# Memory attention: one layer norm in place of two in a row, and split products in place of native ones for q, k and v

## The chip, the core and the metric

The program runs on one core of a Trainium2 chip. The metric is the device time of one execution in microseconds (us); 2867.9 us is the median of three runs (2865.06 to 2869.18). The engines are TensorE (PE, its weight loads PEld), VectorE (DVE), ScalarE (ACT), GpSimd (POOL) and SyncE (SP).

## The reference

The input x has 4 batches of 1024 tokens of 128 features, in float32. Five layers follow, each on a normed x and added back: memory attention, a mixture of experts, a second mixture, a band attention, and the second mixture once more. Only the first layer matters here:

```
x = x + _L0_attn_ref(_layernorm(x), w_qkv, w_out, ln_g, ln_b, mem_beta)      # _layernorm: eps 1e-5, no gain

def _reference_tuple_inner(x, w_qkv, w_out, ln_g, ln_b, mem_beta):           # its x is normed already
    xn = (x - mu) / sqrt(var + 1e-05) * ln_g + ln_b                          # and is normed a second time
    q, k, v = split(xn @ w_qkv, 3)                                           # 16 heads of 64
    qr, kr = rope(q, pos), rope(k, pos)
    # 32 segments of 32 tokens, one after the other, with a running memory (64 x 64) per head
    scores = qr kr^T * 64 ** -0.5, masked;  sdpa = softmax(scores) v
    mem_out = elu1(q) mem / (elu1(q) z + 1e-6)
    out = beta * mem_out + (1 - beta) * sdpa
    prev_v = elu1(k) mem / (elu1(k) z);  mem += elu1(k)^T (v - prev_v);  z += sum(elu1(k))
    return out @ w_out
```

## The kernel before

X lies in on-chip memory as 32 tiles of 128 rows, each the same 32 tokens of the four batches. The memory attention stage (`memory_attention_stage`) takes the tiles one after the other, since the memory runs on from tile to tile. Each engine has its own program (`tile(w)`), and the order of the work is written out by hand in it; semaphores tie the engines together. `in_tiles` unrolls tile 0 and the last two tiles and loops over those between.

The work is staged: while tile w is answered ("back"), the projections of tile w+1 are made ("front"), and the norm of tile w+2.

TensorE's order for a tile is: recall with phi(k) (`recall_k`), turn phi(k), recall with phi(q) in two halves, and between these halves and the two halves of the additions to the memory (`additions`) the fills of q and k of the next tile; then `answers`, `fill_v`, `project`, `scores` of the next tile and `turn_x` of the one after. A fill (`fill`, L1386) makes 512 of the 1024 outputs of q or k as four products of 128 weight columns (m_w_qkv, or m_w_rot for the rotation's other half) with the 128 columns of the turned x (m_xnT). So a tile has eight fills. `fill_v` (L1413) makes v as two products with 512 moving columns each. All these operands are float32, and each such product is two instructions in the trace.

VectorE goes through the softmax's first half, `back_u`, the softmax's second half, `back_o` (L1716 to L1724, outputs m_o), the sine parts of q, the memory's sums (L1730), and between these the norm of tile w+2: `norm_1` (statistics), `norm_2` (m_xn, and the statistics of the result), `norm_3` (m_xn again). GpSimd gives each norm's variance and its power (`rstd_of`, L1590 and L1592), and rotates q and k (`rope`): a product with the cosines (L1598) and a sum with VectorE's sine part (L1601). GpSimd's order is q, the two norms, k. ScalarE copies the raw q and k (L1536), makes their elu parts, copies v and writes m_xnT with gain and offset (L1529).

Other stages of the kernel hold operands in split parts already: a float32r tile "hi", and one "lo" with what the rounding left, and three products hi·hi, hi·lo and lo·hi (L1052 to L1054 with 512 moving columns, L1124 to L1126 with 256).

Of the kernel before, what the change touches and what calls it, by code (L numbers as in the profile page):

```python
# [16 lines left out]
P = 128  # L17
# [1306 lines left out]
def memory_attention_stage(nc, K, io):  # L1324
# [5 lines left out]
    with ExitStack() as ctx:  # L1330
        sb = lambda name, shape, dt=F32: ctx.enter_context(nc.sbuf_tensor(f"m_{name}", shape, dt))
        w_qkv = sb("w_qkv", [P, 3 * INNER])
        w_rot = sb("w_rot", [P, 2 * INNER])
# [6 lines left out]
        stats, mv = sb("stats", [P, 2, 6]), sb("mv", [P, 2, 2])  # L1340
        var, rstd = sb("var", [P, 2]), sb("rstd", [P, 2])
        xn1, xn2 = sb("xn1", [P, D]), sb("xn2", [P, D])
        xnT = sb("xnT", [P, P])
        raw = [sb(f"raw_{n}", [P, PAIRS, P]) for n in "qk"]
# [15 lines left out]
        s = stage_sems(nc, ctx, "m", "loaded emptied set_up passed ln_stats ln_mv ln_var ln_rstd xn1_ready xn2_ready xnT_full xnT_ready "  # L1360
# [21 lines left out]
        def _(pe):  # L1382
            def fill(bank, weights, column, full):

                for k in range(4):
                    last = nc.tensor.matmul(front_ps[bank][:, k * P:(k + 1) * P], weights[:, column + k * P:column + (k + 1) * P], xnT[:, :],  # L1386
                                            start=(k == 0), stop=True, skip_group_check=True)
                last.then_inc(full, 1)

            def turn_x(f):  # L1390
                pe.wait_ge(s.xn2_ready, f + 1)
                wait(pe, s.v_copied, at(f, 2, -1))
                nc.tensor.transpose(front_ps[0][:, 0:P], xn2[:, :], c.ident[:, :]).then_inc(s.xnT_full, 1)

            def fill_q(f, half):
                if half == 0:
                    pe.wait_ge(s.xnT_ready, f + 1)
                wait(pe, s.phik_copied, at(f, 2, half - 1))
                fill(2 * half, w_qkv, 512 * half, s.q_full)
                wait(pe, s.scores_read, f)  # L1400
                fill(2 * half + 1, w_rot, 512 * half, s.q_full)

            def fill_k(f, half):
                pe.wait_ge(s.q_copied, at(f, 2, half + 1))
                fill(2 * half, w_qkv, INNER + 512 * half, s.k_full)
                pe.wait_ge(s.rot_done, at(f, 4, half + 1))
                fill(2 * half + 1, w_rot, INNER + 512 * half, s.k_full)

            def fill_v(f):
                for half in range(2):  # L1410
                    column = 2 * INNER + 512 * half
                    pe.wait_ge(s.k_copied, at(f, 2, half + 1))
                    nc.tensor.matmul(front_ps[2 * half][:, :], xnT[:, :], w_qkv[:, column:column + 512], start=True, stop=True).then_inc(s.v_full, 1)  # L1413

            def turn_phi(w, more):
                if more:
                    pe.wait_ge(s.xnT_ready, w + 2)
# [96 lines left out]
            pe.wait_ge(s.set_up, 4)  # L1514
# [72 lines left out]
        def _(pool):  # L1587
            def rstd_of(f, m):
                pool.wait_ge(s.ln_mv, at(f, 2, m + 1))
                nc.gpsimd.tensor_tensor(var[:, m:m + 1], mv[:, m, 1:2], c.eps[:, 0:1], ALU.add).then_inc(s.ln_var, 1)  # L1590
                pool.wait_ge(s.ln_var, at(f, 2, m + 1))
                nc.gpsimd.tensor_tensor(rstd[:, m:m + 1], var[:, m:m + 1], c.minus_half[:, 0:1], ALU.pow).then_inc(s.ln_rstd, 1)  # L1592
# [10 lines left out]
            def tile(w):  # L1603
# [4 lines left out]
                if norm:  # L1608
                    rstd_of(w + 2, 0)
                    rstd_of(w + 2, 1)  # L1610
# [3 lines left out]
            for f in range(2):  # L1614
                rstd_of(f, 0)
                rstd_of(f, 1)
# [5 lines left out]
        def _(dve):  # L1622
            def stats_of(f, m, source):
                nc.vector.bn_stats(stats[:, m, :], source).then_inc(s.ln_stats, 1)
                wait_alone(dve, s.ln_stats, at(f, 2, m + 1), s.passed)
                nc.vector.bn_aggr(mv[:, m, :], stats[:, m, :]).then_inc(s.ln_mv, 1)

            def norm_1(f):
                stats_of(f, 0, X[:, f, :])

            def norm_2(f):
                dve.wait_ge(s.ln_rstd, at(f, 2, 1))
                nc.vector.tensor_scalar(xn1[:, :], X[:, f, :], mv[:, 0, 0:1], rstd[:, 0:1], ALU.subtract, ALU.mult).then_inc(s.xn1_ready, 1)
                wait_alone(dve, s.xn1_ready, f + 1, s.passed)
                stats_of(f, 1, xn1[:, :])

            def norm_3(f):
                dve.wait_ge(s.ln_rstd, at(f, 2, 2))
                wait(dve, s.xnT_full, f)
                nc.vector.tensor_scalar(xn2[:, :], xn1[:, :], mv[:, 1, 0:1], rstd[:, 1:2], ALU.subtract, ALU.mult).then_inc(s.xn2_ready, 1)  # L1640
# [95 lines left out]
            def tile(w):  # L1736
                more = not (isinstance(w, int) and w == TILES - 1)
                norm = more and not (isinstance(w, int) and w == TILES - 2)
                softmax_1(w)
                back_u(w, 0)  # L1740
# [15 lines left out]
                if norm:  # L1756
                    norm_3(w + 2)
# [9 lines left out]
            pairs = w_qkv[:, 0:2 * INNER].rearrange("p (i two) -> p i two", two=2)  # L1767
            turned_w = w_rot[:, :].rearrange("p (i two) -> p i two", two=2)
            nc.vector.tensor_scalar(turned_w[:, :, 0], pairs[:, :, 1], -1.0, None, ALU.mult).then_inc(s.set_up, 1)
            nc.vector.tensor_copy(turned_w[:, :, 1], pairs[:, :, 0]).then_inc(s.set_up, 1)  # L1770
            dve.wait_ge(s.set_up, 4)
# [1019 lines left out]
```

## Time and profile before

| | |
|---|---|
| profiled execution | 2867.9 us, its span 2866.1 us |
| median of the runs | 2867.9 us (the profiled execution is one of the three) |
| busy in the span | PE 2098.5 us, PEld 1686.1, DVE 2026.5, ACT 1419.8, POOL 1109.2 |
| memory attention | from 299 to about 1160 us of the span |
| within it, 346 to 1105 us | PE busy 682.24 of 759 us, DVE 588.01, ACT 316.83, POOL 383.25; granted clock 0.97 |

An engine's busy share is an average; what a change is worth is read from the waits in the stretch that it touches. A timeline row gives the start, the length from the first instruction's start to the last one's end, engine, line, operation, tiles written and read, shapes and count; in brackets stands the engine's idle time before it and what ended it.

### The profile page before, as it was taken

How to read it: one execution, taken by the hardware profiler on the slowest of the kernel's cores; microseconds unless marked ns; L12 is line 12 of the kernel's file. 1: busy time of each engine (PE TensorE's matmuls, PEld its weight loads, DVE VectorE, ACT ScalarE, POOL GpSimd, SP SyncE). 2: the span in 40 equal slices, each digit the busy share in tenths (PEclk: the TensorE clock that was granted, in tenths of full speed). 3: DMA queues.
4: the chain of work that ended last, by engine and by line, in shares of the span. 5: the costliest groups of instructions: out<-in, count | busy, mean ns of one | idle time of the engine just before them, and what ended most of it. 6: DMA issues, size and time to landing. Idle time of an engine off the chain costs nothing. (4 is left out here: it accounts for less than half of the span.)

```text
span 2866.1 us, 87521 instructions
## 1 busy us (share of the span) xinstructions
PE 2098.5 (73%) x35326; PEld 1686.1 (59%) x35326; DVE 2026.5 (71%) x4863; ACT 1419.8 (50%) x2385; POOL 1109.2 (39%) x937
## 2 busy tenths in 40 slices
PE   3787598899898998569588957656666545558894
PEld 2676477778777786458467955432222223336794
DVE  5787577777777777679774434789999967657443
ACT  1555234444444443347365522469988754436552
POOL 3656344554445543466555631000000131106563
PEclk7789699999999999579788975775566577768997
DMA  4132200000000000022322230000000000002224
GB/s 109 46 101 90 71 2 0 0 0 0 0 0 0 0 0 2 19 76 86 120 83 87 76 96 3 0 0 0 1 0 0 0 1 1 0 22 81 88 76 113
DMA packets 95267, 104.01 MB, mean 36 GB/s; under 512 B 18936, under 2 KB 81000, under 8 KB 94464
## 3 DMA queue, kind: packets, MB, share of 16 engines
q1 hardware_dynamic: 74416, 64.12, 8.1%
q0 software_dynamic: 18176, 37.79, 3.9%
q8 instruction: 91, 1.49, 0.2%
q14 instruction: 72, 0.59, 0.1%
q10 hardware_dynamic: 2512, 0.02, 0.0%
HBM read 60.00 MB, written 46.20 MB: 37 GB/s over the span
## 5 line engine op out<-in xcount | busy, mean ns | idle before, releaser
L2484 POOL TENSOR_TENSOR bw_kT<-b_knT,b_head_of 128x768 f32<-128x768 f32 x40 | 58.5, 1495 | 646.6 <-SPq L2307 489.8
L2281 DVE CUSTOM_DVE_ANT_0 be_logs<-be_joint,be_logs 128x1024 f32<-128x1024 f32 x256 | 293.3, 1221 | 7.6 <-ACT be_logs L2254 7.6
L2254 ACT ACTIVATE be_logs<-be_joint,b_tiny 128x1024 f32<-128x1024 f32 x256 | 281.2, 1118 | 9.8 <-PE be_joint L2224 3.4
L2224 PE MATMUL be_joint<-be_partsT_k,be_partsT_q 64*128 64x512 f32 x512 | 193.7, 761 | 95.2 <-DVE be_sums L2281 91.7
L405 POOL DMA_INDIRECT d_pairs<-s_y_tile,s_x_tiles x156 | 178.8, 1146 | 119.6 <-DVE s_y_tile L1293 95.1
L1598 POOL TENSOR_TENSOR m_roped_q<-m_raw_q,m_cos 128x1024 f32<-128x1024 f32 x32 | 75.9, 2372 | 351.0 <-ACT m_raw_q L1536 351.0
L2224 PEld LDWEIGHTS be_joint<-be_partsT_k,be_partsT_q 64*128 64x128 f32 x512 | 71.4, 275 | 216.4 <-DVE be_sums L2281 212.0
L405 POOL DMA_INDIRECT d_pairs<-g_y_tile,g_x_tiles x156 | 154.0, 987 | 98.0 <-ACT g_y_tile L828 73.3
L332 POOL DMA_INDIRECT d_rows<-g_xn,g_slot x128 | 132.3, 1034 | 82.6 <-DVE g_slot L323 47.3
L332 POOL DMA_INDIRECT d_rows<-s_xn,s_slot x128 | 129.0, 1008 | 70.5 <-issue 37.4
L1293 DVE TENSOR_SCALAR s_y_tile<-s_ps_y,s_x_tiles 128x128 f32<-128x128 f32 x156 | 47.5, 346 | 148.7 <-PE s_ps_y L1142 148.7
L1142 PE MATMUL s_ps_y<-s_down,s_a_tile 128*128 x1248 | 151.7, 275 | 0.0
L1386 PE MATMUL m_front<-m_xnT,m_w_qkv 128*128 128x128 f32 x1024 | 150.3, 290 | 0.5 <-ACT m_xnT L1529 0.5
L1142 PEld LDWEIGHTS s_ps_y<-s_down,s_a_tile 128*128 128x128 f32 x1248 | 145.8, 191 | 0.0
L1212 ACT ACTIVATE s_a_tile<-s_ps_h,s_tile_bias 128x256 f32<-128x256 f32 x312 | 122.7, 475 | 33.0 <-PE s_ps_h L1126 33.0
L1386 PE MATMUL m_front<-m_xnT,m_w_rot 128*128 128x128 f32 x1024 | 136.5, 277 | 0.0
L1386 PEld LDWEIGHTS m_front<-m_xnT,m_w_qkv 128*128 128x128 f32 x1024 | 126.1, 194 | 11.0 <-ACT m_xnT L1529 0.8
L1386 PEld LDWEIGHTS m_front<-m_xnT,m_w_rot 128*128 128x128 f32 x1024 | 126.0, 194 | 0.0
L2351 PE MATMUL bw_exp<-ident,bw_expd 128*96 128x128 f32 x256 | 42.9, 324 | 105.1 <-DVE bw_expd L2509 105.1
L1601 POOL TENSOR_TENSOR m_roped_k<-m_roped_k,m_turned_k 128x1024 f32<-128x1024 f32 x32 | 104.5, 3264 | 4.8 <-POOL m_roped_k L1598 4.6
L1536 ACT COPY m_raw_q<-m_front 128x512 f32<-128x512 f32 x64 | 37.5, 586 | 137.7 <-PE m_front L1386 137.7
L1730 DVE TENSOR_TENSOR m_mem<-m_mem,m_back 128x1040 f32<-128x1040 f32 x64 | 78.9, 1233 | 34.6 <-PE m_back L1463 34.6
(466 smaller groups left out, 6442.7 us busy)
## 6 DMA issues: line engine op xcount, KB each, us to landing
g_x_tiles<-d_rows SPq DMA_DIRECT2D x78, 132.0 KB, 2.1
s_x_tiles<-d_rows SPq DMA_DIRECT2D x78, 132.0 KB, 2.1
d_rows<-d_rows SPq DMA_DIRECT2D x32, 132.0 KB
g_shared<-d_pairs SPq DMA_DIRECT2D x8, 512.0 KB, 7.3
g_xn<-d_pairs SPq DMA_DIRECT2D x8, 512.0 KB, 7.5
s_up_raw<-L_ffn_We SPq DMA_DIRECT2D x16, 256.0 KB, 5.5
s_down<-L_ffn_We SPq DMA_DIRECT2D x16, 256.0 KB, 6.0
s_up_raw<-d_pairs SPq DMA_DIRECT2D x8, 512.0 KB, 8.3
```

Source lines behind the costliest of these rows:

```text
L332: nc.gpsimd.indirect_dma_start(out=self.rows[:, :], out_offset=bass.IndirectOffsetOnAxis(ap=r.slot[:, j, m * GROUP + t:m * GROUP + t + 1], ...
L405: nc.gpsimd.indirect_dma_start(out=pairs[:, :], out_offset=bass.IndirectOffsetOnAxis(ap=x_tile[i % LOADS_AHEAD][:, h, D:D + 1].bitcast(U32 ...
L1142: last = nc.tensor.matmul(y, a_tile[b][:, k, h * P:(h + 1) * P], down[:, bass.ds(experts[i], 1), k * D:(k + 1) * D], start=False, stop=(k ...
L1212: nc.scalar.activation(a_tile[b][:, k, :], ps_h[2 * b + k // 2][:, (k % 2) * SLOT_ROWS:(k % 2 + 1) * SLOT_ROWS], ACT.Silu, bias=tile_bias[ ...
L1386: last = nc.tensor.matmul(front_ps[bank][:, k * P:(k + 1) * P], weights[:, column + k * P:column + (k + 1) * P], xnT[:, :], start=(k == 0) ...
L1598: nc.gpsimd.tensor_tensor(roped[k][:, :, :], raw[k][:, :, :], wide(cos).broadcast_to([P, PAIRS, P]), ALU.mult).then_inc(s.cos_done, 1)
L1601: nc.gpsimd.tensor_tensor(roped[k][:, :, :], roped[k][:, :, :], turned[k][:, :, :], ALU.add).then_inc(s.rope_done, 1)
L1730: nc.vector.tensor_tensor(part, part, back_ps[:, :, 0:4 * AUG].rearrange("p b (c e) -> p b c e", e=AUG), ALU.add).then_inc(s.mem_done, 1)
L2224: last = nc.tensor.matmul(joint_ps[k % DEPTH][:, a, :], partsT[0][rows, b, i * P:(i + 1) * P], partsT[1][rows, b, half * 512:(half + 1) * ...
L2254: nc.scalar.activation(logs[k % DEPTH][:, :, :], joint_ps[k % DEPTH][:, :, :], ACT.Ln, bias=A.tiny[:, :]).then_inc(s.log_ready, 1)
L2281: nc.vector.tensor_tensor_reduce(out=flat, in0=joint_ps[k % DEPTH][:, :, :].rearrange("p a j -> p (a j)"), in1=flat, scale=1.0, scalar=0.0 ...
L2484: last = nc.gpsimd.tensor_tensor(kT[:, h, :, :], A.knT[:, bass.ds(j * GROUP, KEYS), :], A.head_of[:, h:h + 1].unsqueeze(2).broadcast_to([P ...
```

## The change

The two norms become one, whose variance is worked out from the first statistics: var·(1 + eps) + eps² on GpSimd, then the power −1/2, then one product on VectorE. The weights of q, k and v are split once ahead of the tiles into a float32r part and the rest (3072 columns), and the rotated weights are made for both parts (2 x 2048 columns). Of each tile, ScalarE writes the turned x twice (float32, and rounded to float32r as x_high), and VectorE subtracts the two (`low_x`). Each product of q, k and v becomes three: high·x_high, high·x_low, low·x_high. The rest stays.

```diff
             def fill(bank, weights, column, full):
+                high, low = weights
                 for k in range(4):
-                    last = nc.tensor.matmul(front_ps[bank][:, k * P:(k + 1) * P], weights[:, column + k * P:column + (k + 1) * P], xnT[:, :],
-                                            start=(k == 0), stop=True, skip_group_check=True)
+                    out = front_ps[bank][:, k * P:(k + 1) * P]
+                    part = slice(column + k * P, column + (k + 1) * P)
+                    nc.tensor.matmul(out, high[:, part], x_high[:, :], start=(k == 0), stop=False, skip_group_check=True)
+                    nc.tensor.matmul(out, high[:, part], x_low[:, :], start=False, stop=False, skip_group_check=True)
+                    last = nc.tensor.matmul(out, low[:, part], x_high[:, :], start=False, stop=True, skip_group_check=True)
                 last.then_inc(full, 1)
...
-                    nc.tensor.matmul(front_ps[2 * half][:, :], xnT[:, :], w_qkv[:, column:column + 512], start=True, stop=True).then_inc(s.v_full, 1)
+                    nc.tensor.matmul(front_ps[2 * half][:, :], x_high[:, :], w_high[:, part], start=True, stop=False)
+                    nc.tensor.matmul(front_ps[2 * half][:, :], x_high[:, :], w_low[:, part], start=False, stop=False)
+                    nc.tensor.matmul(front_ps[2 * half][:, :], x_low[:, :], w_high[:, part], start=False, stop=True).then_inc(s.v_full, 1)
...
                 act.wait_ge(s.xnT_full, f + 1)
+                wait(act, s.x_low_ready, f)
                 nc.scalar.activation(xnT[:, :], front_ps[0][:, 0:P], ACT.Identity, bias=ln_b[:, :], scale=ln_g[:, :]).then_inc(s.xnT_ready, 1)
+                wait(act, s.v_full, at(f, 2, 0))
+                nc.scalar.activation(x_high[:, :], front_ps[0][:, 0:P], ACT.Identity, bias=ln_b[:, :], scale=ln_g[:, :]).then_inc(s.x_high_ready, 1)
...
-            def rstd_of(f, m):
-                pool.wait_ge(s.ln_mv, at(f, 2, m + 1))
-                nc.gpsimd.tensor_tensor(var[:, m:m + 1], mv[:, m, 1:2], c.eps[:, 0:1], ALU.add).then_inc(s.ln_var, 1)
...
+            def rstd_of(f):
+
+                wait_alone(pool, s.ln_mv, f + 1, s.passed)
+                nc.gpsimd.tensor_scalar(var[:, :], mv[:, 1:2], 1.0 + LN_EPS, LN_EPS * LN_EPS, ALU.mult, ALU.add).then_inc(s.ln_var, 1)
...
-            def norm_3(f):
-                dve.wait_ge(s.ln_rstd, at(f, 2, 2))
...
+            def low_x(f):
+                dve.wait_ge(s.xnT_ready, f + 1)
+                dve.wait_ge(s.x_high_ready, f + 1)
+                nc.vector.tensor_tensor(x_low[:, :], xnT[:, :], x_high[:, :].bitcast(F32), ALU.subtract).then_inc(s.x_low_ready, 1)
...
                 softmax_1(w)
+                if more:
+                    low_x(w + 1)
                 back_u(w, 0)
...
-            nc.vector.tensor_scalar(turned_w[:, :, 0], pairs[:, :, 1], -1.0, None, ALU.mult).then_inc(s.set_up, 1)
-            nc.vector.tensor_copy(turned_w[:, :, 1], pairs[:, :, 0]).then_inc(s.set_up, 1)
...
+            nc.vector.tensor_copy(w_high[:, :], w_qkv[:, :]).then_inc(s.split_step, 1)
+            dve.wait_ge(s.split_step, 1)
+            nc.vector.tensor_tensor(w_low[:, :], w_qkv[:, :], w_high[:, :].bitcast(F32), ALU.subtract).then_inc(s.split_step, 1)
+            dve.wait_ge(s.split_step, 2)
+            for kept, swapped in ((w_high, rot_high), (w_low, rot_low)):
+                nc.vector.tensor_scalar(by_pair(swapped)[:, :, 0], by_pair(kept)[:, :, 1].bitcast(F32), -1.0, None, ALU.mult).then_inc(s.split_step, 1)
+                nc.vector.tensor_copy(by_pair(swapped)[:, :, 1], by_pair(kept)[:, :, 0].bitcast(F32)).then_inc(s.split_step, 1)
```

GpSimd in a tile with a norm, from the rotation of q to that of k (the name left of the arrow is written, those right of it are read), before:

```order
L1598 TENSOR_TENSOR m_roped_q<-m_raw_q,m_cos 128x1024
L1601 TENSOR_TENSOR m_roped_q<-m_roped_q,m_turned_q 128x1024
L1590 TENSOR_TENSOR m_var<-m_mv,eps 128x1
L1592 TENSOR_TENSOR m_rstd<-m_var,minus_half 128x1
L1590 TENSOR_TENSOR m_var<-m_mv,eps 128x1
L1592 TENSOR_TENSOR m_rstd<-m_var,minus_half 128x1
L1598 TENSOR_TENSOR m_roped_k<-m_raw_k,m_cos 128x1024
L1601 TENSOR_TENSOR m_roped_k<-m_roped_k,m_turned_k 128x1024
```

And in the changed kernel:

```order
L1611 TENSOR_TENSOR m_roped_q<-m_raw_q,m_cos 128x1024
L1614 TENSOR_TENSOR m_roped_q<-m_roped_q,m_turned_q 128x1024
L1602 TENSOR_SCALAR m_var<-m_mv 128x1
L1605 TENSOR_TENSOR m_rstd<-m_var,minus_half 128x1
L1611 TENSOR_TENSOR m_roped_k<-m_raw_k,m_cos 128x1024
L1614 TENSOR_TENSOR m_roped_k<-m_roped_k,m_turned_k 128x1024
```

The second pair of variance and power is gone; the rotation of k stands behind one pair.

VectorE, from the scores (m_scores) to the first correction of v (m_u), which TensorE's recall with phi(q) waits for; before:

```order
L1665 SCALAR_TENSOR_TENSOR m_scores<-m_front,m_causal 128x8x32 x2
L1670 TENSOR_REDUCE m_smax<-m_scores 128x16
L1672 TENSOR_TENSOR m_scores<-m_scores,m_smax 128x512
L1703 RECIPROCAL m_rden<-m_back 128x8
L1705 TENSOR_TENSOR m_held<-m_back,m_rden 128x512
L1708 TENSOR_TENSOR m_u<-m_v,m_held 128x2x4x64
```

And in the changed kernel:

```order
L1672 SCALAR_TENSOR_TENSOR m_scores<-m_front,m_causal 128x8x32 x2
L1677 TENSOR_REDUCE m_smax<-m_scores 128x16
L1679 TENSOR_TENSOR m_scores<-m_scores,m_smax 128x512
L1647 TENSOR_TENSOR m_x_low<-m_xnT,m_x_high 128x128
L1710 RECIPROCAL m_rden<-m_back 128x8
L1712 TENSOR_TENSOR m_held<-m_back,m_rden 128x512
L1715 TENSOR_TENSOR m_u<-m_v,m_held 128x2x4x64
```

The low part of the next tile's x now stands ahead of the first correction of v.

## Rows read from the trace of the kernel before

**Rows 1.** Windows of two tiles: stretch, length, busy of PE PEld DVE ACT POOL, clock, DMA.

```profile
746.94:772.36 25.42, 22.39 (x797) 19.84 (x798) 19.90 (x36) 10.67 (x15) 12.78 (x8) 1.00 0.00 0
772.36:798.28 25.92, 24.01 (x797) 20.39 (x797) 19.61 (x35) 10.63 (x15) 12.79 (x8) 0.93 0.00 0
```

**Rows 2.** Timeline of PE over one tile (start, length, engine, line, operation, count [idle]).

```profile
746.94 1.28 PE L1428 MATMUL m_front<-m_roped_k,m_roped_q 64*32 64x32 f32 x128 [1.12 <-POOL m_roped_k L1601]
...
754.05 1.06 PE L1386 MATMUL m_front<-m_xnT,m_w_rot 128*128 128x128 f32 x8
...
758.50 0.90 PE L1463 MATMUL m_back<-m_u,m_phi_k 32*64 32x65 f32 x64 [0.61 <-issue]
...
764.14 1.99 PE L1473 MATMUL m_back<-ident,m_o 32*128 32x32 f32 x64
...
767.47 1.98 PE L1413 MATMUL m_front<-m_w_qkv,m_xnT 128*128 128x512 f32 x4
769.29 1.95 PE L1486 MATMUL m_back<-m_w_out,m_oT 128*128 128x128 f32 x16
772.36 0.85 PE L1428 MATMUL m_front<-m_roped_k,m_roped_q 64*32 64x32 f32 x77 [1.12 <-POOL m_roped_k L1601]
```

**Rows 3.** Timeline of all engines, the way of k in the tile at 721.51.

```profile
737.93 0.59 ACT L1536 COPY m_raw_k<-m_front 128x512 f32<-128x512 f32 x1 [2.19 <-PE m_front L1386]
...
739.20 1.21 POOL L1590 TENSOR_TENSOR m_var<-m_mv,eps 128x1 f32<-128x1 f32 x1 [1.26 <-DVE m_mv L1626]
...
741.01 2.37 POOL L1598 TENSOR_TENSOR m_roped_k<-m_raw_k,m_cos 128x1024 f32<-128x1024 f32 x1
...
743.53 3.26 POOL L1601 TENSOR_TENSOR m_roped_k<-m_roped_k,m_turned_k 128x1024 f32<-128x1024 f32 x1 [0.16 <-POOL m_roped_k L1598]
```

**Rows 4.** Timeline of PE, the scores on both sides of a tile without norm.

```profile
1105.32 1.28 PE L1428 MATMUL m_front<-m_roped_k,m_roped_q 64*32 64x32 f32 x128 [1.11 <-POOL m_roped_k L1601]
...
1129.59 0.61 PE L1428 MATMUL m_front<-m_roped_k,m_roped_q 64*32 64x32 f32 x47
```

**Rows 5.** Timeline of PE, the product for v in the tile at 772.36.

```profile
792.89 3.68 PE L1413 MATMUL m_front<-m_w_qkv,m_xnT 128*128 128x512 f32 x4
```

**Rows 6.** Timeline of PE in a later stage: split products of 256 and 512 columns.

```profile
2621.61 0.40 PE L1053 MATMUL s_ps_h<-s_x_hi,s_up 128*128 128x512 f32 x1
...
2622.54 0.39 PE L1054 MATMUL s_ps_h<-s_x_lo,s_up 128*128 128x512 f32 x1
...
2821.16 0.28 PE L1125 MATMUL s_ps_h<-s_x_hi,s_up_tile 128*128 128x256 f32 x1
...
2822.46 0.28 PE L1135 MATMUL s_ps_y<-s_down_bias,d_ones_r 128*128 x1
```

**Rows 7.** By line: instructions with ns min/median/max, first and last start, forms.

```profile
L1386 PE MATMUL m_front<-m_xnT,m_w_rot x1024: 275/275/421, 317.7 to 1122.4; 128*128 128x128 f32 x171
L1386 PEld LDWEIGHTS m_front<-m_xnT,m_w_rot x1024: 192/192/333, 317.5 to 1122.2; 128*128 128x128 f32 x171
L1126 PEld LDWEIGHTS s_ps_h<-s_x_lo,s_up_tile x312: 187/188/330, 1546.6 to 2825.6; 128*128 128x128 f32 x156
L1886 PE MATMUL bp_n_ps<-b_ones,bp_squares x128: 250/352/373, 1733.4 to 1801.7; 128*128 128x1 f32 x128
```

**Rows 8.** Timeline of PE in a later stage: products with one moving column.

```profile
1733.40 1.83 PE L1886 MATMUL bp_n_ps<-b_ones,bp_squares 128*128 128x1 f32 x15 [1.20 <-ACT bp_squares L1913]
```

**Rows 9.** DVE: by line, and the timeline of the first tile's norm.

```profile
L1734 DVE TENSOR_TENSOR X<-X,m_back x32: 286/289/289, 361.8 to 1158.8; 128x128 f32 x29, 128x128 f32<-128x128 f32 x3
L1278 DVE CAST s_up_tile<-s_up x78: 682/683/730, 1534.4 to 2822.0; 128x1024 fp32r x78
L397 DVE TENSOR_TENSOR X<-X,g_xn x8: 1224/1225/1226, 287.6 to 1424.5; 128x1024 f32<-128x1024 f32 x8
...
312.30 0.35 DVE L1633 TENSOR_SCALAR m_xn<-X,m_mv,m_rstd 128x128 f32<-128x128 f32 x1 [0.96 <-POOL m_rstd L1592]
...
314.36 0.35 DVE L1640 TENSOR_SCALAR m_xn<-m_xn,m_mv,m_rstd 128x128 f32<-128x128 f32 x1 [0.94 <-POOL m_rstd L1592]
```

More of the change, by code:

```diff
@@ L1398, in fill_q @@
                 wait(pe, s.phik_copied, at(f, 2, half - 1))
-                fill(2 * half, w_qkv, 512 * half, s.q_full)
+                fill(2 * half, (w_high, w_low), 512 * half, s.q_full)
                 wait(pe, s.scores_read, f)
-                fill(2 * half + 1, w_rot, 512 * half, s.q_full)
+                fill(2 * half + 1, (rot_high, rot_low), 512 * half, s.q_full)
             def fill_k(f, half):
                 pe.wait_ge(s.q_copied, at(f, 2, half + 1))
-                fill(2 * half, w_qkv, INNER + 512 * half, s.k_full)
+                fill(2 * half, (w_high, w_low), INNER + 512 * half, s.k_full)
@@ L1406, in fill_k @@
                 pe.wait_ge(s.rot_done, at(f, 4, half + 1))
-                fill(2 * half + 1, w_rot, INNER + 512 * half, s.k_full)
+                fill(2 * half + 1, (rot_high, rot_low), INNER + 512 * half, s.k_full)
             def fill_v(f):
                 for half in range(2):
-                    column = 2 * INNER + 512 * half
+                    part = slice(2 * INNER + 512 * half, 2 * INNER + 512 * (half + 1))
                     pe.wait_ge(s.k_copied, at(f, 2, half + 1))
-                    nc.tensor.matmul(front_ps[2 * half][:, :], xnT[:, :], w_qkv[:, column:column + 512], start=True, stop=True).then_inc(s.v_full, 1)
+                    nc.tensor.matmul(front_ps[2 * half][:, :], x_high[:, :], w_high[:, part], start=True, stop=False)
+                    nc.tensor.matmul(front_ps[2 * half][:, :], x_high[:, :], w_low[:, part], start=False, stop=False)
+                    nc.tensor.matmul(front_ps[2 * half][:, :], x_low[:, :], w_high[:, part], start=False, stop=True).then_inc(s.v_full, 1)
@@ L1512, in tile @@
                     turn_x(w + 2)
-            pe.wait_ge(s.set_up, 4)
+            pe.wait_ge(s.split_step, 6)
             turn_x(0)
@@ L1587, in _ @@
         def _(pool):
[L1588 to L1592 removed]
+            def rstd_of(f):
+                wait_alone(pool, s.ln_mv, f + 1, s.passed)
+                nc.gpsimd.tensor_scalar(var[:, :], mv[:, 1:2], 1.0 + LN_EPS, LN_EPS * LN_EPS, ALU.mult, ALU.add).then_inc(s.ln_var, 1)
+                pool.wait_ge(s.ln_var, f + 1)
+                wait(pool, s.xn_ready, f)
+                nc.gpsimd.tensor_tensor(rstd[:, :], var[:, :], c.minus_half[:, 0:1], ALU.pow).then_inc(s.ln_rstd, 1)
             def rope(f, k):
@@ L1766, in _ @@
             dve.wait_ge(s.loaded, 16 * (LOADS - 1))
-            pairs = w_qkv[:, 0:2 * INNER].rearrange("p (i two) -> p i two", two=2)
-            turned_w = w_rot[:, :].rearrange("p (i two) -> p i two", two=2)
-            nc.vector.tensor_scalar(turned_w[:, :, 0], pairs[:, :, 1], -1.0, None, ALU.mult).then_inc(s.set_up, 1)
-            nc.vector.tensor_copy(turned_w[:, :, 1], pairs[:, :, 0]).then_inc(s.set_up, 1)
-            dve.wait_ge(s.set_up, 4)
+            by_pair = lambda w: w[:, 0:2 * INNER].rearrange("p (i two) -> p i two", two=2)
+            nc.vector.tensor_copy(w_high[:, :], w_qkv[:, :]).then_inc(s.split_step, 1)
[5 more added lines that the diff above has]
+                nc.vector.tensor_copy(by_pair(swapped)[:, :, 1], by_pair(kept)[:, :, 0].bitcast(F32)).then_inc(s.split_step, 1)
+            dve.wait_ge(s.set_up, 2)
             nc.vector.reciprocal(over_beta[:, :], beta[:, :])
@@ L1776, in _ @@
                 norm_2(f)
-                norm_3(f)
+            low_x(0)
             front_rope(0, 0)
```

43 lines of the change are left out of this document (18 added, 25 removed).

## The prediction

> **What bounds the kernel now.** I read the page first: where the memory-attention stage lies and how busy each engine is in it. Only this stage changes (about 299 to 1160 us of the span); 32 tiles run in it. Then I read the timeline of TensorE over one tile, from one group of score products to the next, and asked at each group what ended the idle time before it. A steady tile takes 25.42 us (746.94 to 772.36), and TensorE is busy for 22.39 us of it at the full granted clock, 1.00 [rows 1, 2]. TensorE stands still for the results of others at two places that the change touches: 0.61 us before the additions to the memory (they wait for the outputs o that VectorE scales) and 1.12 us before the scores, which wait for GpSimd's rotated k [rows 2].
>
> Why GpSimd is late: the copied k is there at 737.93 + 0.59 = 738.52, but GpSimd takes it up only at 741.01. Between them stands the second norm's variance, for which GpSimd waits 1.26 us on VectorE and then works 1.21 us, and its power. From there 2.37 + 3.26 us of rotation end at 746.8, and the scores start at 746.94 [rows 2, 3]. A tile without a norm for a later tile shows the same stage with this hold gone: 24.27 us (1105.32 to 1129.59), with no wait before its scores [rows 4].
>
> One more thing has to be seen before adding up: in some tiles the 512-column product for v runs at half the rate. In the tile at 772.36 its four instructions fill 3.68 us instead of 1.98, the tile's granted clock is 0.93 instead of 1.00 and its time 25.92 us, and the scores then follow the projection without a wait [rows 1, 2, 5]. The clock fell to the lower level (1.2 GHz) behind the small products of the answers. Counting tile starts in the timeline, 9 of the 28 steady tiles are of this kind and 19 of the other; the first two and the last with a successor (24.27 us) stand apart.
>
> **The change, part by part.** *Projections of q and k.* Eight fills per tile, each of 4 outputs of 128 columns. Now every output is one native product, which the trace shows as two instructions: 8 instructions in a fill, one every (1.06 − 0.275) / 7 = 0.112 us [rows 2, 7]. After: three single-part products, so 12 in a fill; per tile 32 × 3 = 96 instead of 64. What one costs at 128 columns is the step on which all depends, and no row shows it: every split product in the trace has at least 256 columns. At 256 columns it takes 1.30 / 11 = 0.118 us, at 512 columns 0.93 / 4 = 0.232 us [rows 6]. A line through these two would give 0.061 us at 128 columns; that is the low end. But each product also loads 128 columns of weights. These loads last as long for split parts (188 ns) as for native ones (192 ns), so the load of split parts isn't a shorter one [rows 7]. What a stream of such loads costs when almost nothing is multiplied is seen where one column moves per product: 15 in 1.83 us, the last 0.25 us long, so 1.58 / 14 = 0.113 us [rows 7, 8]. The high end is that a short split product costs as much as a whole native one, 0.224 us. I take 0.112 us, by the nearest row: the loads set the pace, as they already do now or nearly so. Then the fills grow by 32 × 0.112 = 3.58 us per tile.
>
> The Trainium skill ("TensorE: Matmul & The Clock Gate", Back-to-back issue gap) says that a stream of pairs of load and product sustains about 81 ns a product at 128 columns. That speaks for less; the pairs with one moving column above took 0.113 us. By the page's figure the 96 products would take 7.8 us, 0.6 us more than the 64 now, and the time would come out near 2857 us.
>
> *Product for v.* Per tile 4 instructions in 1.82 us now (767.47 to 769.29 [rows 2]); after, 6 split ones of 512 columns at 0.232 us and the same 0.1 us of change-over: 1.49 us, so −0.33 us. In the 9 tiles with v at half rate both about double: 1.82 + 1.70 = 3.52 us against some 2.85 us, −0.7 us.
>
> *The low part of x.* VectorE gets one subtraction of 128 x 128 between the softmax's first half and the answers' first step, which runs without a gap now; the same shape takes 0.29 us [rows 9]. The first read of q waits for that chain, so +0.28 us per tile. ScalarE's second activation costs nothing, since it lies in idle time between the first one and the softmax; with that cover gone it would cost less than the 0.59 us that ScalarE takes for a copy of four times the columns [rows 3].
>
> *One norm instead of two.* It takes a wait of GpSimd (1.26 us), two of its operations and three of VectorE's from each tile. VectorE's lie in its slack. GpSimd's hold on k goes: from the last fill of raw k to the rotated k it then needs 0.8 (the copy and the ways to and from it) + 2.4 + 0.2 + 3.3 = 6.7 us [rows 3], while TensorE needs 1.4 (one more fill) + 3.33 (answers, 764.14 to 767.47) + 1.49 + 2.0 (projection) = 8.2 us to come to the scores [rows 2]. So the 1.12 us go, and TensorE's own work is late next. Likewise the 0.61 us before the additions go, since the four fills of q, dearer by 1.8 us together, stand ahead of them, while VectorE comes only 0.28 us later.
>
> *Sum per tile.* +3.58 − 0.33 + 0.28 − 0.61 − 1.12 = +1.80 us in each of the 19 tiles, 34 us. In the 9 tiles with v at half rate there is no wait at the scores to give back: +3.58 − 0.7 + 0.28 − 0.61 = +2.55 us, 23 us. The three others have little idle time too: 3 us each, 9 us.
>
> *Before the first tile.* VectorE casts 3072 columns (3 × 0.68 us), subtracts them (3 × 1.23 us) and turns four tables where it turned two (2 × 0.68 us more): +7.1 us, all ahead of the first fill. The second pass of the norm there goes, 314.36 − 312.30 = −2.1 us; the low part of x and the second activation bring some +1 us [rows 9]; and 12 more products before q is complete cost 1.3 us at the full and 2.7 us at the half clock, say 2. Together +8 us, an estimate.
>
> Sum: 34 + 23 + 9 + 8 = +74 us on the profiled execution's own 2867.9 us, which is also the median of the runs: 2942 us. I say **2940 us**. Moving the product's cost over its near rows, 0.109 to 0.118 us, moves this by −9 to +18 us; the other estimates by 15 us either way; so 2915 to 2970 us for this case.
>
> **The rivals.** *Faster: the weight load hides.* If a short split product costs only its columns, 0.061 us, the fills shrink by 0.33 us a pair of fills. The additions then wait for VectorE still, but the k fills, v and the wait at the scores give 0.66 + 0.33 + 1.12 − 0.28 = 1.8 us per tile back, 1.2 us in those with v at half rate: −45 us, some −3 us in the other three, +6 us at the start: 2826 us. It decides at 0.088 us per product, where the 74 us are eaten up. For it: the line through 256 and 512 columns. Against it: no stream of 128-column loads in the trace goes faster than 0.11 us a load, and the loads of split parts last as long as all others.
>
> *Much slower: a short split product costs two passes, or the clock halves in the fills.* At 0.224 us the tile grows by another 96 × 0.112 = 10.8 us, 31 times, 333 us: some 3275 us. It could come from the array (nothing shorter than 256 columns is seen), or from the clock, which falls behind the answers' small products now and might fall behind short split ones too. Against it: at 256 columns nothing is lost, and the clock holds in the fills and in the groups on both sides of them now. If the clock fell in only some fills, the time lies between, from 2970 us on.
>
> *The merged norm brings nothing*, since something else holds k: no, the tile without norm shows it going [rows 4]; and if it stayed, it would be hidden behind TensorE's 8.2 us anyway. No price.
>
> **How the numbers follow.** Chances: the forecast 0.74; the hidden load 0.08, faster but for a sliver; two passes or a half clock 0.18, of which 0.05 stay below 3010 us. A measurement of this kernel can tell about 0.2%, 5.7 us, from no change. Faster 0.08, no change 0.02, slower 0.90. The range 2868 to 3010 us holds the forecast's own, the upper sliver of the first rival and the mild cases of the second, 0.81.
>
> **What would show it.** In the timeline after: 12 products per fill, one every 0.11 us, a pair of fills 2.9 us long (now 1.98); no idle time of TensorE before the additions and before the scores; the wait of the first read of q longer by 0.3 us; GpSimd idle before k instead of waiting for a second variance; tiles of 27.2 us, some of 28.4 us. Fills of 1.7 us a pair show the first rival, of 5.5 us the second, with the granted clock saying which of its two causes. I am wrong if a product at 128 columns costs clearly less than 0.1 us or more than 0.13 us, or if the clock drops more often than now.

## The result and the profile after

The changed kernel takes 2993.4 us (median of ten runs, 2980.7 to 3144.6) against 2868.3 us before: 1.042 times as long (95% interval 1.040 to 1.044; by this ratio 2988 us), +120 us where +74 were forecast. Two of the ten, near 3140 us at a lower granted clock, and single runs of that kind further down are left out of every ratio here. The profiled execution takes 2980.7 us (span 2978.9), 112.8 us more than the one of before.

TensorE's timeline over one tile at full clock, some rows (start, length, engine, line, operation; in brackets idle time ahead and its end; of the scores in the last row the first 34 products):

```profile
477.06 0.85 PE L1445 MATMUL m_back<-m_mem,m_phi_qT 64*32 64x65 f32 x64 [1.02 <-DVE m_u L1715]
477.84 0.33 PE L1391 MATMUL m_front<-m_x_high,m_w_high 128*128 128x128 f32 x1
478.23 0.28 PE L1391 MATMUL m_front<-m_x_high,m_w_high 128*128 128x128 f32 x1
478.56 0.27 PE L1391 MATMUL m_front<-m_x_high,m_w_high 128*128 128x128 f32 x1
...
484.28 0.92 PE L1471 MATMUL m_back<-m_u,m_phi_k 32*64 32x65 f32 x64
...
491.62 1.99 PE L1481 MATMUL m_back<-ident,m_o 32*128 32x32 f32 x64
493.54 1.49 PE L1487 MATMUL m_back<-m_expsT,m_v 32*64 32x32 f32 x128
494.96 0.50 PE L1419 MATMUL m_front<-m_w_high,m_x_high 128*128 128x512 f32 x1
...
496.44 1.95 PE L1494 MATMUL m_back<-m_w_out,m_oT 128*128 128x128 f32 x16
498.32 0.46 PE L1436 MATMUL m_front<-m_roped_k,m_roped_q 64*32 64x32 f32 x34
```

From the second high·high product of a fill on, it is 0.33 to 0.34 us to the next (three products): a product steps by 0.112 us, from start to start. The additions (L1471) and the scores (L1436) wait for nothing; before they waited 0.61 and 1.12 us [rows 2]. v takes 496.44 − 494.96 = 1.48 us. This tile is as forecast, and a little better. The stretches say where the rest went (busy time of each engine, granted clock, DMA): the start from the first fill on, tiles 0 and 1, three of the 28 steady tiles, and all 28 and tile 1 together.

```profile
core 0: us, PE busy (x) PEld busy (x) DVE busy (x) ACT busy (x) POOL busy (x), PEclk, DMA share, GB/s
318.84:343.80 24.96, 23.41 (x103) 22.33 (x104) 6.69 (x6) 8.92 (x11) 10.31 (x4) 0.52 0.00 1
343.80:385.19 41.39, 39.03 (x831) 36.50 (x831) 17.74 (x33) 11.05 (x16) 11.04 (x6) 0.63 0.01 3
385.19:415.17 29.98, 28.33 (x833) 26.27 (x832) 18.50 (x34) 11.05 (x16) 11.35 (x6) 0.89 0.01 3
...
471.50:498.32 26.82, 25.32 (x833) 23.77 (x832) 18.50 (x34) 10.89 (x16) 11.37 (x6) 1.00 0.00 0
498.32:527.93 29.61, 28.11 (x833) 26.18 (x832) 18.50 (x34) 11.02 (x16) 11.34 (x6) 0.88 0.00 0
527.93:556.19 28.26, 26.77 (x833) 24.89 (x832) 18.50 (x34) 10.97 (x16) 11.33 (x6) 0.94 0.00 0
...
385.19:1210.43 825.24, 781.88 (x24100) 728.77 (x24100) 536.48 (x986) 318.48 (x464) 329.08 (x174) 0.93 0.00 0
```

The same stretches before: the start, tile 0, and the 28 steady tiles.

```profile
315.84:333.55 17.71, 12.08 (x69) 10.80 (x70) 8.32 (x10) 8.50 (x11) 12.22 (x7) 0.79 0.00 1
333.55:361.70 28.15, 27.04 (x798) 22.98 (x798) 19.90 (x35) 10.80 (x15) 12.77 (x8) 0.78 0.01 4
388.99:1105.32 716.33, 641.49 (x22317) 561.20 (x22317) 557.50 (x1009) 298.20 (x420) 357.88 (x224) 0.98 0.00 0
```

Before, 9 of 28 steady tiles lost time to the clock. Now 23 do: 14 take 28.0 to 28.3 us, 9 take 29.6, and only 5 are at 26.82. Inside the tile at 498.32 one sees where:

```profile
513.00:518.50 5.50, 5.50 (x109) 5.29 (x108) 3.46 (x7) 1.85 (x3) 3.74 (x4) 1.00 0.00 0
518.50:522.50 4.00, 4.00 (x194) 3.87 (x193) 2.84 (x3) 1.33 (x2) 3.84 (x2) 0.70 0.00 0
522.50:525.30 2.80, 2.80 (x12) 2.22 (x8) 0.00 (x0) 1.60 (x2) 1.39 (x1) 0.50 0.00 0
525.30:528.00 2.70, 2.70 (x28) 2.58 (x33) 0.00 (x0) 0.58 (x1) 0.00 (x0) 0.70 0.00 0
```

The fills of k run at 1.00; the clock falls to the lower level (1.2 GHz) within the answers (518.43 to 522.50), v runs at 0.50, and the clock is back in the projection.

At the start and in tile 0 it is the fills themselves that run at the lower level, with TensorE busy throughout (the start's fills; then those of tile 0):

```profile
318.84:340.00 21.16, 21.16 (x98) 21.06 (x99) 5.24 (x5) 7.75 (x9) 7.01 (x3) 0.50 0.00 1
...
352.00:380.00 28.00, 28.00 (x467) 27.06 (x471) 11.17 (x19) 6.36 (x8) 11.04 (x6) 0.52 0.01 3
```

| part | before | after | more | forecast |
|---|---|---|---|---|
| to the first scores | 333.55 | 343.80 | 10.3 | 8 |
| tile 0 | 28.15 | 41.39 | 13.2 | 3 |
| tile 1 | 27.29 | 29.97 | 2.7 | 3 |
| 28 steady tiles | 716.3 | 795.3 | 78.9 | 57 |
| last with a successor | 24.27 | 28.23 | 4.0 | 3 |
| all behind | 1736.5 | 1740.2 | 3.7 | 0 |

The steady tiles split in two: work at full clock, 28 × (26.82 − 25.42) = 39.2 us, and clock, 795.3 − 28 × 26.82 = 44.3 us against 716.3 − 28 × 25.42 = 4.6 before, so 39.7 us more. The last line lies in stages that the change leaves alone; in the runs below that part takes 1733.7 to 1743.6 us, so it isn't followed up.

### The profile page after: what moved, and what is told of

It is laid out like the page before. It is cut to its first block and busy times, and to the rows that moved or that the text cites. A ratio compares the mean times of both kernels' runs of the same rounds, so it can differ in the third digit from the quotient of the medians.

```text
span 2978.9 us, 89638 instructions
## 1 busy us (share of the span) xinstructions
PE 2242.2 (75%) x36414; PEld 1864.1 (63%) x36414; DVE 1987.9 (67%) x4803; ACT 1429.6 (48%) x2417; POOL 1064.9 (36%) x873
## 5 line engine op out<-in xcount | busy, mean ns | idle before, releaser
L1391 PE MATMUL m_front<-m_x_high,m_w_high 128*128 128x128 f32 x512 | 151.1, 295 | 1.6 <-DVE m_x_low L1647 1.6
L1393 PE MATMUL m_front<-m_x_high,m_rot_low 128*128 128x128 f32 x512 | 145.1, 283 | 0.0
L1392 PE MATMUL m_front<-m_x_low,m_rot_high 128*128 128x128 f32 x512 | 145.1, 283 | 0.0
L1391 PE MATMUL m_front<-m_x_high,m_rot_high 128*128 128x128 f32 x512 | 145.0, 283 | 0.0
L1393 PE MATMUL m_front<-m_x_high,m_w_low 128*128 128x128 f32 x512 | 144.6, 282 | 0.0
L1392 PE MATMUL m_front<-m_x_low,m_w_high 128*128 128x128 f32 x512 | 144.6, 282 | 0.0
L1741 DVE TENSOR_TENSOR X<-X,m_back 128x128 f32 (+1 forms) x32 | 9.2, 288 | 179.2 <-PE m_back L1494 179.2
```

What stands on the lines that cost most here:

```text
L1391: nc.tensor.matmul(out, high[:, part], x_high[:, :], start=(k == 0), stop=False, skip_group_check=True)
L1392: nc.tensor.matmul(out, high[:, part], x_low[:, :], start=False, stop=False, skip_group_check=True)
L1393: last = nc.tensor.matmul(out, low[:, part], x_high[:, :], start=False, stop=True, skip_group_check=True)
```

## Experiments

Two theories stood at the start. A: streams of short split products bring TensorE's clock down, or fail to bring it up. B: how often the clock falls behind the answers follows only from how the tile's length lines up. A was then parted into A1 (it is that a 128-column product multiplies in only part of its step) and A2 (it is the split form). The kernel before ran beside each of them, at 2867 to 2871 us.

**The merged norm alone.** One `rstd_of` and one pass instead of two, all products native.

> The kernel before with the merged norm alone: one statistics pass per tile, all projections native. A full-clock tile should be 25.42 - 1.12 = about 24.3 us, as the tile without a norm took (24.27), with no wait of TensorE before the scores. Theory A (the clock falls more often in the changed kernel because its fills are now streams of short split products): with native fills the share of tiles with v at half rate stays about a third (9 of 28 before), so about 19 tiles win 1.1 us, the prologue wins 2 us, and the time is 2840 to 2848 us. Theory B (how many tiles run v at half rate follows only from how the length of a tile lines up, whatever the products): the share may move either way, 2835 to 2870 us, and it would be seen in the granted clock of the steady tiles (0.97 before).

2838.5 us, 0.990 of before (0.988 to 0.991), just under A's numbers. Steady tiles:

```profile
437.41:461.65 24.24, 22.33 (x798) 19.83 (x797) 18.50 (x33) 10.65 (x15) 11.91 (x6) 1.00 0.00 0
485.90:511.84 25.94, 24.03 (x799) 20.43 (x798) 18.50 (x33) 10.65 (x15) 11.90 (x6) 0.93 0.00 0
```

A tile at full clock takes 24.25 us, as expected once GpSimd's hold on k is gone; 6 of 28 tiles lose to the clock. This half of the change is a gain of 1%, and this kernel beats both the one before and the changed one.

**The split alone** (two norms, all projections split).

> The changed kernel with two norms again, all projections split. The forecast said that the second norm would be hidden behind TensorE's longer fills: then no more than 10 us either side of the changed kernel's 2988 us, and no wait of TensorE before the scores. If the merged norm is what the changed kernel gains by (GpSimd is still late for k), it is some 1.1 us a tile dearer in the tiles at full clock, 3000 to 3025 us, and the scores wait for GpSimd. Under theory A the granted clock of the steady tiles stays at about 0.93, under theory B it can move with the tile's length.

2989.9 us, 1.041 (1.039 to 1.044). The scores do wait in a tile at full clock, which takes 27.49 us:

```profile
701.89 1.28 PE L1436 MATMUL m_front<-m_roped_k,m_roped_q 64*32 64x32 f32 x128 [0.59 <-POOL m_roped_k L1612]
```

So both expectations half missed: the second norm isn't hidden (0.67 us a tile), and the time is still the changed kernel's, since 11 of 28 tiles keep the clock here and 5 there. With equal fills another tile length goes with another mix, which fits that much of B.

**Only v split, x's low part on VectorE between the additions.**

```diff
                 back_mem(w, 0)
+                if more:
+                    low_x(w + 1)
```

> The merged norm, and only the product for v from split parts (six products of 512 columns); q and k native, the low part of x taken late, where VectorE has slack. Against the merged norm alone the tile should win the 0.33 us of v at full clock and 0.7 us where v runs at half rate: about 10 to 15 us less over the stage, while the prologue gets a cast and a subtraction of 1024 columns more (about 2 us): some 2830 us, if the fills stay at full clock. Theory A: the share of tiles with v at half rate stays as with native fills. Theory B: it moves with the tile's length, 2820 to 2860 us.

2870.5 us, 1.001 (0.999 to 1.002): 32 us worse than the merged norm alone, with 25.68 us a tile at full clock, where some 2830 us were expected. The clock isn't what costs it: 10 of 28 tiles have a mean of 0.93 or less, but the whole stretch of 28 is just 2 us longer than 28 tiles at full clock. VectorE's rows, and GpSimd's beside them:

```profile
890.32 2.08 DVE L1645 TENSOR_TENSOR m_x_low<-m_xnT,m_x_high 128x128 fp32r<-128x128 f32 x1
...
894.08 2.38 DVE L1640 TENSOR_SCALAR m_xn<-X,m_mv,m_rstd 128x128 f32 x1
```

```profile
889.89 2.36 POOL L1612 TENSOR_TENSOR m_roped_q<-m_roped_q,m_turned_q 128x1024 f32<-128x1024 f32 x1 [0.17 <-POOL m_roped_q L1609]
...
894.01 2.37 POOL L1609 TENSOR_TENSOR m_roped_k<-m_raw_k,m_cos 128x1024 f32<-128x1024 f32 x1
```

The subtraction (0.29 us for its shape [rows 9]) ends with GpSimd's sum (892.25), and the norm, pushed behind it, ends with GpSimd's next product (896.38) and takes 2.38 us, elsewhere 0.35 [rows 9]. The Trainium skill ("SBUF — State Buffer", SBUF: two separate sides) says that VectorE operations with two SBUF inputs and GpSimd's take turns at a shared pair of ports for the whole instruction; the subtraction's row agrees.

**The same with the subtraction on GpSimd**, at the head of its tile.

```diff
+                    low_x(w + 1)
                     rope(w + 1, 0)
```

> The kernel before with the merged norm and only v split, as run before, but x's low part is subtracted on GpSimd at the head of its tile, where it waits 11 us for q, instead of on VectorE between the two additions to the memory. Theory: the 2.0 us that the subtraction took on VectorE (0.29 us for the same shape elsewhere) was waiting for GpSimd's product with the cosines, and pushed the norm behind the next one; away from there the tile should be the merged norm's 24.25 us less 0.33 us for v, 23.9 us, and the time about 2830 us, some 40 us under the 2870 us with the subtraction on VectorE. Rival: v split in itself costs the 1.4 us a tile (its six products behind the answers, or ScalarE's second activation): about 2870 us again.

2838.5 us, 0.988 (0.986 to 0.991): the 32 us are back. So the place of the subtraction was the cause. A tile takes 24.10 us, not 23.9: GpSimd's 0.46 us now lengthen one step of VectorE's softmax, 0.86 us instead of 0.69:

```profile
658.49 0.46 POOL L1608 TENSOR_TENSOR m_x_low<-m_xnT,m_x_high 128x128 fp32r<-128x128 f32 x1 [2.99 <-ACT m_x_high L1538]
```

```profile
658.63 0.86 DVE L1679 TENSOR_TENSOR m_scores<-m_scores,m_smax 128x512 f32<-128x512 f32 x1
```

Against the merged norm alone it is a draw.

**v native in the changed kernel**, as two products of 512 columns.

> The changed kernel with v native again (q and k split). At full clock the tile should be 0.33 us longer than the changed kernel's 26.82, so 27.15; where v runs at half rate the native product costs about 0.8 us more than the split one (3.5 to 3.7 against 2.7 to 2.9). Theory A (short split products in the fills keep the clock down): as many tiles with v at half rate as in the changed kernel, about 22 of 28, so 2988 + 6 x 0.33 + 22 x 0.7 = about 3005 us, granted clock about 0.93. Theory B: the share changes with the tile's length; if it falls back to a third, about 2975 us.

3601.8 us (3520.7 to 3610.1), and neither theory's number. TensorE stops in each tile at the head of the loop's code (6.8 to 8.1 us in the 28 steady ones), and the instruction queue moves 344 packets in the execution instead of 92:

```profile
1072.92 0.32 PE L1399 MATMUL m_front<-ident,m_xn 128*128 128x128 f32 x1
1080.97 2.07 PE L1443 MATMUL m_back<-m_mem,m_phi_kT 64*32 64x65 f32 x128 [7.73 <-issue]
```

and in the queues of this one tile (packets, MB, share):

```profile
q8 instruction: 9, 0.15, 1.4%
```

The loop's instructions are fetched anew in each tile (9 packets); in this tile, as in 26 of the 28, the clock falls in the stop and all eight fills then run at 0.213 us a product. For v it decides nothing.

**v native in four products of 256 columns**, which gives the code another length.

> The changed kernel with v native again, as four products of 256 columns instead of two of 512, so that TensorE's code has another length: with two of 512 its instructions were fetched anew in every tile (some 9 instruction packets a tile, and a stop of 7.5 us in each), which hid what v does to the clock. If the fetching is gone: a tile at full clock should be 0.33 us longer than the changed kernel's 26.82 us, so 27.15. Theory C1 (v's split products are what lifts the clock again in the changed kernel's tiles; native ones of the same columns lift it too): the mix of tiles stays about the same, 2990 to 3010 us. Theory C2 (a tile without split v stays at half clock once it has fallen, as almost all tiles did with the two of 512): 1.6 times the tile, over 3300 us. If the fetching is still there, about 3600 us again.

3031.6 us, 1.053 (1.048 to 1.058), with 92 instruction packets. Between C1 and C2: tiles at full clock take 27.15 us to the hundredth, but six of the 32 lose the clock in the first fills of q and run on at half clock. Tile 0, a steady tile of each kind, and the stretches of the last from 533 us on:

```profile
344.62:372.96 28.34, 25.99 (x833) 24.24 (x833) 18.30 (x33) 11.05 (x16) 11.41 (x6) 1.00 0.02 4
...
475.70:502.86 27.16, 25.67 (x835) 24.15 (x834) 18.50 (x34) 10.98 (x16) 11.34 (x6) 1.00 0.00 0
...
530.01:570.64 40.63, 39.17 (x834) 36.76 (x833) 18.01 (x34) 11.01 (x16) 11.10 (x6) 0.62 0.00 0
...
533.00:536.00 3.00, 2.01 (x108) 1.71 (x94) 2.80 (x7) 1.66 (x3) 0.00 (x0) 1.00 0.00 0
536.00:560.00 24.00, 24.00 (x327) 23.03 (x319) 11.56 (x23) 6.34 (x8) 7.42 (x5) 0.54 0.00 0
560.00:566.00 6.00, 6.00 (x194) 5.78 (x195) 1.77 (x2) 0.51 (x2) 3.68 (x2) 0.50 0.00 0
566.00:570.60 4.60, 4.60 (x24) 3.96 (x22) 0.00 (x0) 1.69 (x3) 0.00 (x0) 0.72 0.00 0
```

The fills and the answers (536 to 566 us) don't bring the clock back; v and the projection do (last line), with native products as with split ones. Tile 0 (first line) has the changed kernel's split fills behind like pauses, and keeps 1.00 throughout: 28.34 us against 41.39. So split fills of 128 columns can hold a clock that is up, and whether tile 0 loses it hangs on more than its fills.

**Twice the columns.** As many products, x moved twice in each, so the multiplying doubles and the values of q and k are altered.

```diff
-                    nc.tensor.matmul(out, high[:, part], x_high[:, :], start=(k == 0), stop=False, skip_group_check=True)
...
+                    nc.tensor.matmul(out, high[:, part], twice(x_high), start=(k == 0), stop=False, skip_group_check=True)
```

Here `twice` reads the 128 columns two times in a row; the other two products are changed in the same way.

> The changed kernel with as many products and weight loads in the fills of q and k, but each moves 256 columns (x twice) instead of 128, so the multiplying is doubled; the values of q and k are altered by it. At 256 columns a product steps by 0.118 us instead of 0.112, so a tile at full clock should be 96 x 0.006 = 0.6 us longer: 27.4 us. Theory A1 (the clock stays low because a product of 128 columns multiplies only during a part of its step): the clock rises soon after the first fill as with native products, tile 0 takes about 28 instead of 41.4 us, the start is 10 us shorter, fewer tiles have v at half rate: about 2950 us, less than the changed kernel in spite of the doubled work. Theory A2 (it is the split form, whatever the length) and theory B (only how the tile's length lines up): start and tile 0 as in the changed kernel, 2988 + 28 x 0.6 = about 3005 us or more.

2934.5 us, 1.022 (1.020 to 1.024): more multiplying, yet some 55 us less time than the changed kernel (1.042 − 1.022 of 2868). A2 falls, and so does B as the only cause. Tile 0 takes 31.43 us, not the 28 of the expectation. The start:

```profile
318.92:323.50 4.58, 4.58 (x21) 4.58 (x22) 0.00 (x0) 0.59 (x1) 0.00 (x0) 0.50 0.00 0
323.50:328.00 4.50, 4.50 (x42) 4.50 (x41) 1.38 (x2) 2.50 (x3) 1.88 (x1) 1.00 0.02 4
```

A product steps by 0.213 us in the first line and by 0.113 in the second, as native ones did before (0.213 and 0.112). In the changed kernel the split ones of 128 columns step by 0.213 through all fills of the start, and in tile 0 from the second fill to the last.

**Padded with zeros**: the same 256 columns, half of them zeros, so that the values stay.

```diff
+                    wide_x = slice(P, 3 * P) if k < 3 else slice(0, 2 * P)
...
+                    nc.tensor.matmul(out, high[:, part], pad_high[:, wide_x], start=(k == 0), stop=False, skip_group_check=True)
```

In `pad_high` and `pad_low` x lies between 128 columns of zeros on either side.

> The changed kernel with the moving side of every split product in the fills of q and k padded with 128 columns of zeros: 256 moved columns per product as in the run with x twice, but the zeros add nothing to the neighbouring output, so the values stay those of the changed kernel. If the clock follows how long TensorE multiplies per product, whatever the numbers, this is the run with x twice again: full tile 27.26 us, tile 0 about 31 us, 2930 to 2940 us, some 55 us faster than the changed kernel with twice the columns. If it were the numbers themselves (multiplying zeros doesn't lift the clock), start and tile 0 stay at half clock: 2988 + 31 x 0.44 = about 3000 us.

2933.8 us, 1.023 (1.022 to 1.025). All 28 steady tiles keep the clock:

```profile
339.75:371.23 31.48, 30.36 (x832) 27.61 (x832) 18.24 (x33) 11.16 (x16) 11.38 (x6) 0.80 0.02 4
...
428.22:455.57 27.35, 25.86 (x832) 24.05 (x831) 18.42 (x34) 10.95 (x16) 11.31 (x6) 1.00 0.00 0
```

28 × 27.35 = 765.8 us, and they take 765.7. Padding costs 27.35 − 26.82 = 0.53 us a tile and takes away the 44.3 us of the clock; tile 0 wins 9.9 us. The Trainium skill ("TensorE: Matmul & The Clock Gate", HAM oscillation — how this bites in real kernels) advises, for a kernel with a thin side M whose clock falls in waits for DMA, to restructure its loop or to pad M. Padding pays here too, by some 53 us (1.042 − 1.023 of 2868), but without such waits: in the fills that stay at 0.50 TensorE has no idle time. The tile's length alone isn't the cause either: 27.35 us lie between the 27.15 of the run with v in products of 256 columns, where 18 of 28 steady tiles lost to the clock, and the 27.49 of the split alone, where 17 did.

**Half the loads.** Two weight blocks in a fill instead of four, half of the weights of q and k left out, 256 columns each.

> As the run with 256 columns, but with two weight blocks in a fill instead of four (half of the weights of q and k is left out): six products of 256 columns, as many moved columns as the changed kernel's twelve of 128. If the weight loads set the pace of a short product, a fill takes 6 x 0.118 = 0.7 us instead of 1.33 and the eight fills of a tile 5 us less, until VectorE or GpSimd end the tile: tiles of 23 to 25 us, 2790 to 2850 us. If the moved columns set it, the fill stays at 1.3 us and the time near the changed kernel's 2988 us. For the clock: theory A1 has tile 0 and the start at full clock, A2 and B at half.

2828.1 us, 0.985 (0.984 to 0.987), tiles of 23.51 us at full clock. As many columns as in the changed kernel, half the loads, 3.3 us less a tile; a product of 256 columns steps by 0.113 to 0.114 us, one of 128 by 0.112. So at 128 columns the columns don't set the pace. That the load does, and not some fixed cost of a product, fits the scores, whose 128 small products take 1.29 us in all. The clock fell in some tiles here too (24.85 us), so long products don't rule it out.

**Raw fills native, turned ones split**, and **native raw fills in the start only**.

> The changed kernel with the four fills of raw q and k native again and the four turned ones split: 64 products instead of 96 split ones, and 32 native ones of two instructions, so 16 steps less per tile, 16 x 0.112 = 1.8 us: 25.0 us at full clock. Theory A1 and A2: the native fills lift the clock at the start and behind the answers, so start and tile 0 are as in the kernel before (tile 0 about 29 us instead of 41.4), few tiles with v at half rate: 2860 to 2880 us. Theory B: the start's and tile 0's 20 us stay or follow the tile's length, about 2930 us.

> The changed kernel with four fills native before the first tile only: raw q and k of tile 0; all others stay split. Shown so far: with 128-column split fills the start and the first tile run at half clock to its end (products every 0.213 us, tile 0 41.4 us); with raw fills native everywhere the clock rises in the fills of the start and tile 0 takes 28.7 us. Theory A1a (the short split stream doesn't lower the clock, it only fails to raise it): once raised by the native fills the clock stays up through the split fills of tile 0: the start wins about 5 us, tile 0 about 12 us, 2988 - 17 = about 2971 us, and tile 0 has products every 0.112 us. Theory A1b (the short split stream itself lowers the clock): it falls again in tile 0's fills, tile 0 stays near 40 us, about 2983 us.

3177.6 us (1.107) and 3241.0 us (1.128): in both the loop's code is fetched anew in each tile (343 and 344 packets), so neither total tells anything of the theories. The second has the changed kernel's loop, with other code ahead of it. Their starts lie ahead of the loop and can be read. With raw fills native everywhere tile 0 takes 28.69 us, as forecast by A. With native ones only in the start it takes 42.4 us, and A1a's number is missed:

```profile
327.20:334.00 6.80, 6.56 (x52) 5.96 (x51) 4.57 (x5) 6.24 (x8) 6.53 (x3) 1.00 0.00 0
334.00:346.00 12.00, 7.08 (x329) 6.08 (x329) 7.88 (x13) 3.27 (x7) 4.07 (x2) 0.64 0.01 3
346.00:371.00 25.00, 25.00 (x307) 23.96 (x290) 9.99 (x20) 6.16 (x8) 7.25 (x5) 0.50 0.01 2
371.00:376.50 5.50, 5.50 (x193) 5.41 (x192) 1.82 (x2) 0.19 (x1) 3.80 (x2) 0.50 0.01 3
376.50:380.70 4.20, 4.20 (x32) 3.60 (x23) 0.00 (x0) 2.18 (x3) 0.00 (x0) 0.79 0.01 4
```

The native fills raise the clock, split ones among them run at 1.00 (first line); it falls in the pause and the small products ahead of tile 0's fills (second), and 25 us of split fills leave it at 0.50 (third), until v's 512 columns come (last). So A1a's first half holds, the short stream doesn't raise the clock; that it would stay up through tile 0 was wrong, as it had fallen ahead of the fills. Its second half, that a clock once up stays up through split fills, is seen in this run's steady tiles: in 27 of the 28 the clock is up again before the fills or in their first products, and from there the split ones step by 0.112 us to the last.

**Left open.** Why the clock falls behind the answers in one tile and not in the next, and whether a split stream of 128 columns can itself let it fall: in most tiles it holds through all fills, in those of 40.63 us, and in the changed kernel's tile 0, it fell in the first pair, behind pauses. What it is in a longer product that brings the clock up is open too; zeros do it. The runs show what makes the fall rarer (longer products: 0 of 28 steady tiles padded, 23 as changed), not the exact rule.

## Why the prediction was right and wrong

- **A product at 128 columns, 0.112 us: right**, 0.111 to 0.112 in the trace, and the columns don't set it (as many columns with half the loads: 3.3 us a tile less). The rival of the hidden load falls.
- **v −0.33 us: right**; with v native a tile at full clock took 27.15 us instead of 26.82.
- **The low part of x, +0.28: nearly right**; the first read of q starts 5.56 us into the tile, before 5.33. Its price hangs on its place: with it on VectorE between the additions a tile took 25.68 us, with it on GpSimd 24.10.
- **The waits at the additions and the scores go: right.** The merged norm is worth 1.17 us a tile with native products.
- **"If it stayed, it would be hidden": wrong.** With split products the second norm still costs 0.67 us at full clock. The 6.7 us set against TensorE's 8.2 were those of one norm; with the hold of 741.01 − 738.52 = 2.49 us [rows 3] GpSimd needs 9.2.
- **+1.80 us a tile: a little high**, +1.40 measured, mostly since a pair of fills grew by 0.84 us (1.98 to 2.82), not by 0.90.
- **Which tiles lose to the clock: the step that failed.** The sum took over the 9 of 28 from before at 0.75 us more each, 7 us; there are 23, and the clock costs 39.7 us more. The prediction had named the case ("or if the clock drops more often than now") and gave it a chance, but not a price in the sum.
- **The start and tile 0: the same step.** Three us were put down for tile 0 and two for the longer fills of the start, at a clock in between. Native fills had raised the clock there: before, their step goes from 0.213 to 0.112 us at 322 us, 6 us behind the first one. The split ones never did, so from the first fill to the scores it is 24.96 us instead of 17.71, and 41.39 for tile 0, where the clock fell in the second fill; that it fell there hangs on more than the fills, as the 28.34 us with v in products of 256 columns show. The start's total, 10.3 against 8, comes near by luck: ahead of the first fill it grew by 318.84 − 315.84 = 3.0 us where 6 were put down, since VectorE's work behind the loads began at 306.83 us here and at 309.21 before; from the first fill on it grew by 7.3 where 2 were.
- **The second rival** put the half clock into the fills. It came true at the start and in tile 0; in the steady tiles the lower clock struck the answers and v instead, and the fills kept the full clock.

Together: work at full clock came out 11 us under the forecast in the steady tiles, the clock 33 us over it there, and all other parts of the table 17 us over: the 39 us between 74 and 112.8. By the ratio's 2988 us the forecast's own 2915 to 2970 us were missed; the time lies in the whole range, to 3010, only by what was left there for a clock that falls more often.

## What to carry to other kernels

Before native products are replaced by more and shorter ones, count not only the products at the load's pace but ask which streams now lift TensorE's clock, and whether the new ones still would. A busy TensorE row is no answer: 25.00 of 25.00 us busy at a granted clock of 0.50. Take a change of two parts apart: the merged norm alone is 1.0% faster than before, the split costs 150 us on top of it.

## What the runs showed of the hardware

- Multiplying zeros keeps the clock up: 128 zero columns more per product made the changed kernel some 53 us faster, with 28 of 28 steady tiles at full clock instead of 5.
- The place of a loop's code counts: the changed kernel's loop of TensorE ran without being fetched anew, and with other code ahead of it was fetched in each tile (9 packets, stops of 4.4 to 5.1 and 2.0 to 2.8 us). Of other loops, those with 815 and 829 products a tile were fetched so, those with 797 and 834 not, so the length alone doesn't tell. The Trainium skill ("Runtime: NRT & Kernel Launch", Instruction fetch mechanics) tells of such a stop when a taken branch's target is no longer held; the rows agree: the stops stand at the head of the loop, with instruction packets in each tile, and the longest, with v native in two products, last 6.8 to 8.1 us.
- A 128 x 128 subtraction on VectorE took 2.08 us beside GpSimd's rotation and 0.29 us elsewhere.
